# Local attention's rotary step: sines multiplied ahead of the rotation, both parts added in PSUM

### Which function is being tuned?

```python
q = l2norm(q) * qs
k = l2norm(k) * ksc
# rotary_xpos
q = q * cos * scale + rotate_half(q) * sin * scale
k = k * cos / scale + rotate_half(k) * sin / scale
o = local_attention(q, k, v)      # softmax over 2 windows of keys
x = x + o @ wo
```

### What was edited?

The sines are now multiplied onto the cast tile in SBUF, ahead of the rotation. TensorE adds the cosine part (through an identity) and the rotated sine part in one PSUM accumulation, and the last multiplication reads that sum from PSUM. N now goes ahead of R in the steps, the bank is free of R when the last multiplication is done (`qk_l`) instead of the sine multiplication (`u2`), and VectorE's `out` has other places in the steps.

```diff
@@ x_slot
-        return None if m is None else ("R", m)
+        return None if m is None else ("N", m)
     m = chain_unit((a - 1, a, a, a + 1, a + 1)[t])
     if m is not None:
-        return ("RRNRN"[t], m)
+        return ("NNRNR"[t], m)
@@ y_slot
     if w == 0 or t == 0:
         m = chain_unit(a - 1 + t)
-        return None if m is None else ("N", m)
+        return None if m is None else ("R", m)
@@ bank7_free
         if kind == "R":
-            pe.wait_ge(S("u2").h, S("u2").at((l, n)))
+            pe.wait_ge(S("qk_l").h, S("qk_l").at((l, n)))
@@ p_tensor
         elif u == 8:
-            pe.wait_ge(S("u2").h, S("u2").at((l, 2)))
+            pe.wait_ge(S("qk_l").h, S("qk_l").at((l, 2)))
@@ r_tensor
-        pe.wait_ge(S("raw").h, S("raw").at((l, "m", m)))
+        pe.wait_ge(S("u2").h, S("u2").at((l, m)))
         if m >= 3:
             bank7_free(pe, ("R", m))
-        pe.matmul(pb[:, r_bank(m), :], rrs[:, m % 2, :], raw[:, m % 4, :], start=True, stop=True).then_inc(
+        elif m == 2:
+            pe.wait_ge(S("qk_l").h, S("qk_l").at((l, 0)))
+        pe.matmul(pb[:, r_bank(m), :], b.c_id[:], tb[:, m % 4, :], start=True, stop=False)
+        pe.matmul(pb[:, r_bank(m), :], rrs[:, m % 2, :], u2b[m % 2][:], start=False, stop=True).then_inc(
             S("rot_mm").h, S("rot_mm").tick((l, m)))
@@ tensor (N ahead of R for the first three tiles as well)
+        n_tensor(pe, 0)
         r_tensor(pe, 0)
-        n_tensor(pe, 0)
...
@@ scalar (Ln no longer split from its Exp around the next step's exponential)
-            if late is not None:
-                n_ln(sc, late)
...
-            if late is not None:
-                n_root(sc, late)
...
@@ p_vector
-        if m >= 4:
-            ve.wait_ge(S("rot_mm").h, S("rot_mm").at((l, m - 4)))
...
+        if m >= 2:
+            ve.wait_ge(S("rot_mm").h, S("rot_mm").at((l, m - 2)))
         ve.tensor_tensor(tb[:, m % 4, :], raw[:, m % 4, :], rt[:, w, 0 if kind == "Q" else 2, :], ALU.mult).then_inc(
             S("u1").h, S("u1").tick((l, m)))
-
-    def r_vector(ve, m):
-        w = m // 8
-        ve.wait_ge(S("rot_mm").h, S("rot_mm").at((l, m)))
-        ve.tensor_tensor(u2b[m % 2][:], pb[:, r_bank(m), :], rt[:, w, 1 if m % 2 else 3, :], ALU.mult).then_inc(
+        ve.tensor_tensor(u2b[m % 2][:], raw[:, m % 4, :], rt[:, w, 1 if kind == "Q" else 3, :], ALU.mult).then_inc(
             S("u2").h, S("u2").tick((l, m)))
-        ve.wait_ge(S("u2").h, S("u2").at((l, m)))
-        ve.wait_ge(S("u1").h, S("u1").at((l, m)))
-        ve.tensor_tensor(tb[:, m % 4, :], tb[:, m % 4, :], u2b[m % 2][:], ALU.add).then_inc(
-            S("rot").h, S("rot").tick((l, m)))
@@ out_vector
-        ve.wait_ge(S("rot").h, S("rot").at((l, m)))
+        ve.wait_ge(S("rot_mm").h, S("rot_mm").at((l, m)))
...
-        ve.tensor_tensor(qk_dst(m), tb[:, m % 4, :], rb[:, m % 2, :], ALU.mult).then_inc(
+        ve.tensor_tensor(qk_dst(m), pb[:, r_bank(m), :], rb[:, m % 2, :], ALU.mult).then_inc(
             S("qk_l").h, S("qk_l").tick((l, m)))
@@ vector, in each step
             use = x_slot(w, c, t)
+            if late is not None:
+                out_vector(ve, late)
             slot_vector(ve, use)
...
             if p_unit(w, c, t) is not None:
                 p_vector(ve, p_unit(w, c, t))
+            if use is not None and use[0] == "R":
+                out_vector(ve, use[1])
             slot_vector(ve, y_slot(w, c, t))
-            if late is not None:
-                out_vector(ve, late)
-            if use is not None and use[0] == "N":
-                out_vector(ve, use[1])
             use = y_slot(w, c, t)
-            late = use[1] if use is not None and use[0] == "N" else None
+            late = use[1] if use is not None and use[0] == "R" else None
```

More of the change, by code:

```diff
@@ L1525, in tensor @@
         p_tensor(pe, 2)
+        n_tensor(pe, 0)
         r_tensor(pe, 0)
-        n_tensor(pe, 0)
         p_tensor(pe, 3)
+        n_tensor(pe, 1)
         r_tensor(pe, 1)
-        n_tensor(pe, 1)
         for u in range(4, 8):
             p_tensor(pe, u)
+        n_tensor(pe, 2)
         r_tensor(pe, 2)
-        n_tensor(pe, 2)
         s_tensor(pe, 0)
@@ L1593, in scalar @@
             sc.wait_ge(S("gl_neg").h, S("gl_neg").at("all"))
-        late = None
         for g, (w, c, t) in enumerate(STEPS):
-            if late is not None:
-                n_ln(sc, late)
             sc.wait_ge(S("sl_mm").h, S("sl_mm").at((l, g)))
@@ L1614, in scalar @@
                 n_scalar(sc, use[1])
-            use = y_slot(w, c, t)
-            if use is not None and use[0] == "N":
-                late = use[1]
     def cast_vector(ve, w, part):
@@ L1690, in slot_vector @@
     def slot_vector(ve, use):
-        if use is not None and use[0] == "R":
-            r_vector(ve, use[1])
         if use is not None and use[0] == "W":
@@ L1800, in vector @@
         p_vector(ve, 2)
-        r_vector(ve, 0)
         p_vector(ve, 3)
-        r_vector(ve, 1)
         out_vector(ve, 0)
@@ L1808, in vector @@
             p_vector(ve, u)
-        r_vector(ve, 2)
         if l == 0:
```

### Where does the old version spend its time?

How to read it: one execution, slowest core, us unless ns; L and a number is a source line. 1 busy time by engine, 2 the same in 40 slices (tenths; PEclk the granted TensorE clock), 3 DMA queues, 4 the chain that set the end, 5 groups by cost and what they waited for, 6 DMA issues and landing times. The chain is left out here.

```text
span 2242.9 us, 30233 instructions; the slowest of 8 cores (2235.7 to 2242.9 us)
## 1 busy us (share of the span) xinstructions
PE 2084.4 (93%) x9956; PEld 827.2 (37%) x9956; DVE 1045.3 (47%) x1589; ACT 1112.5 (50%) x1248; POOL 108.3 (5%) x183
## 2 busy tenths in 40 slices
PE   5999999999999868998999999998888999999994
PEld 2332223222223323333444444443333444444442
DVE  5323323434355787676225322227678423535436
ACT  3688888999996536655112011105666312123211
POOL 1000000000000000000000011000000000001111
PEclk8999999999999989999999999999999999999997
DMA  9000000110031520002453466340001244547744
GB/s 216 10 10 1 10 11 2 28 48 20 1 132 46 156 91 1 1 1 45 69 101 54 77 113 113 51 88 18 1 1 29 49 77 84 94 77 123 109 77 75
DMA packets 46020, 129.44 MB, mean 58 GB/s; under 512 B 11936, under 2 KB 12192, under 8 KB 44720
## 3 DMA queue, kind: packets, MB, share of 16 engines
q0 software_dynamic: 29248, 90.52, 24.2%
q1 hardware_dynamic: 16624, 36.99, 4.9%
HBM read 193.29 MB, written 17.30 MB: 94 GB/s over the span
## 5 line engine op out<-in xcount | busy, mean ns | idle before, releaser
L855 ACT ACTIVATE arena<-ps,negb 128x1024 bf16<-128x1024 f32 x512 | 553.3, 1116 | 53.4 <-PE ps L745 50.9
L2144 ACT ACTIVATE arena<-ps,s_b1i 128x512 bf16<-128x512 f32 x168 | 115.4, 687 | 440.9 <-PE ps L1962 439.8
L1958 PE MATMUL ps<-arena 128*128 128x512 bf16 x1408 | 332.3, 379 | 1.6 <-DVE arena L2265 1.6
L2265 DVE SCALAR_TENSOR_TENSOR arena<-ps,s_b1i,arena 128x512 bf16<-128x512 f32 (+1 forms) x176 | 132.0, 750 | 405.9 <-ACT arena L2144 400.3
L1962 PE MATMUL ps<-arena 128*128 128x512 bf16 x1344 | 317.5, 379 | 0.0
L1981 PE MATMUL ps<-arena 128*128 128x512 bf16 x1408 | 305.5, 379 | 2.1 <-DVE arena L2265 2.1
L761 PE MATMUL ps<-arena 128*128 128x512 bf16 x1022 | 305.8, 386 | 1.5 <-DVE arena L865 1.0
L745 PE MATMUL ps<-x_res 64*128 64x512 bf16 x1024 | 200.2, 387 | 10.7 <-ACT arena L855 7.0
L1981 PEld LDWEIGHTS ps<-arena 128*128 128x128 bf16 x1408 | 137.5, 98 | 169.0 <-issue 3.8
L1958 PEld LDWEIGHTS ps<-arena 128*128 128x128 bf16 x1408 | 137.4, 98 | 168.7 <-issue 4.4
L1962 PEld LDWEIGHTS ps<-arena 128*128 128x128 bf16 x1344 | 131.5, 98 | 158.6
(11 more groups left out here) (263 smaller groups left out, 2044.2 us busy)
## 6 DMA issues: line engine op xcount, KB each, us to landing
arena<-w1t POOLq DMA_DIRECT2D x84, 512.0 KB, 5.3
arena<-w2t POOLq DMA_DIRECT2D x32, 704.0 KB, 6.8
yT<-x_res SPq DMA_DIRECT2D x8, 1024.0 KB, 4.2
yT<-x_res POOLq DMA_DIRECT2D x28, 256.0 KB, 7.6
arena<-xq SPq DMA_DIRECT2D x3, 2048.0 KB, 16.7
arena<-wkvh POOLq DMA_DIRECT2D x12, 512.0 KB, 7.7
x_res<-xq SPq DMA_DIRECT2D x5, 1024.0 KB, 9.9
x_res<-wqk POOLq DMA_DIRECT2D x8, 512.0 KB, 5.1
```

The source lines that it names most:

```text
L855: sc.activation(pt[:, sl:sl + 2, :], pb[:, 2 * (gi % 2):2 * (gi % 2) + 2, :], AF.Exp, bias=negb[:, gi // 16:gi // 16 + 1], scale=0.125).th ...
L1958: mm = pe.matmul(pb[:, sg, :], w1b[jp][:, ci, 0:128], xh[:, sg, ci, :], start=(ci == 0), stop=(ci == 7))
L2144: sc.activation(gel[:, sg, :], pb[:, 2 + sg, :], AF.Gelu, bias=b.s_b1i[:, l, 2 * j + 1:2 * j + 2]).then_inc(S("gelu").h, S("gelu").tick((l ...
L2265: ve.scalar_tensor_tensor(G[0:n, j, o:o + QB], pb[0:n, sg, :], b.s_b1i[0:n, l, 2 * j:2 * j + 1], gel[0:n, sg, :], ALU.add, ALU.mult).then_inc(
```

### How long did it take before?

| | before |
|---|---|
| time, median of 3 executions | 2244.15 us (2243.25 to 2256.67) |
| profiled execution: time, and span of its slowest core | 2244.45 us, 2242.9 us |
| TensorE (PE) busy | 2084.4 us, 93% |
| VectorE (DVE) busy | 1045.3 us, 47% |
| ScalarE (ACT) busy | 1112.5 us, 50% |
| TensorE's granted clock, slowest core | 0.978 |

### What was predicted before the run?

The prediction took TensorE to bound the local-attention stages: 14 us of matmuls plus bank 7 waits of 43, 29 and 17 us sum to +103 us, less 40 given back, put as +60: 2304 us, range 2268 to 2338.

### Did it help?

Run time went up by 5.8%.

The change made the kernel slower: 2376.5 us against 2244.15 us (medians of undisturbed executions; the program has a slower state now and then, whatever the kernel, which is left out), ratio 1.0581 with a 95% interval of 1.0562 to 1.0599. The forecast was 2304 us, so the direction held and the size did not: 132 us were lost instead of 60.

What follows compares the result with a forecast made beforehand.

Steps and rivals of the forecast that it cites:

- TensorE sets the pace in the windowed attention: Local-attention stages: TensorE busy 46.85 of 50 us, VectorE 35.55, ScalarE 30.09; TensorE's added work and waits decide the time.
- VectorE's saving buys nothing: Local-attention stages: VectorE loses 64 additions of about 0.42 us, 27 us, which by itself shortens nothing.
- the output projection would wait for the bank 16 times: Output projection after a projection, 8 steps a layer: start slips from 889.50 to near 892.3, 16 x 2.7 = 43 us.
- the norm product would wait 46 us: Next norm product: some 1.8 us about 16 times after step-end rotations (29 us), about 1.2 us 14 times in window 0 (17 us).
- 64 matmuls cost 14 us: TensorE gains 64 matmuls at 0.216 us each, the price of projection matmuls: +14 us.
- about 40 us of older waits would be given back: TensorE: 8.4 us norm-product waits, 16.2 us rotation waits and part of the scores' exponential waits return; 40 us taken off.
- The norm product's waits for the sine multiplication: Norm product on TensorE: its waits for the sine multiplication, 8.4 us, are given back.
- 16.2 us of waits for the Ln and the residual addition: Rotation on TensorE: its waits for the Ln and the residual addition, 16.2 us, are given back.
- the sum itself: Whole kernel: added matmuls and bank 7 waits sum to +103 us, less 40 us given back, put down as +60.

### Why was the prediction right in direction and short by over half?

The main cause of the slowdown is that the rotary sum now stays in the one shared PSUM bank until VectorE's last multiplication, which stood in VectorE's list behind the next projection's cast, square and two products. With that multiplication alone moved (ahead of the projection's work in the steps whose rotation stands ahead of the projection, right behind the square in the others) the kernel took 2261 us instead of 2376.5 us, against 2244 us before the change.

- That TensorE sets the pace in the windowed attention, and that VectorE's saving buys nothing: held. VectorE's busy time fell from 1045.3 to 1018.5 us, by the 27 us forecast, and the kernel became 132 us slower.
- That the output projection would wait for the bank 16 times, 2.7 us each, 43 us in all: held. The profile shows 44.8 us in 20 places; 14 of them wait 2.8 to 3.0 us each. With the multiplication ahead of the projection's work, where the rotation stands ahead of it, these waits were 4.7 us.
- That the norm product would wait 46 us (29 behind rotations at a step's end, 17 in window 0): too small. It waited 66.9 us, in 36 places instead of 30. The waits behind rotations at a step's end came to 28 us, near the forecast. Twelve waits in window 0 make 23 us instead of 17. Ten places where the norm product follows a rotation that stood ahead of its projection wait 1.4 to 2.1 us each, 16 us in all, and were not counted.
- That 64 matmuls cost 14 us: probably high as long as the waits are there. Without those of the cosine part the changed kernel was 8.5 us faster (about 2 to 13 by the intervals), and TensorE's idle time grew by 9.2 us: a part of them stood in time that TensorE waited anyway.
- That about 40 us of older waits would be given back: the sum held, its parts only in part, so some luck is in it. The new waits for the bank are 112.8 us (with 1.1 us of the projection's), the idle time grew by 72.8; the difference is 40. The norm product's waits for the sine multiplication went as forecast. But the rotation, which was to lose 16.2 us of waits for the Ln and the residual addition, still waits 7.7 us for the Ln (9.1 before); the rest came from waits that were not named or not sized, as the scores' for the exponentials (11.7 to 4.1 us).
- The step that failed is the sum itself: it priced every matmul at its full-clock 0.216 us and had no term for TensorE's clock. By the measured numbers, 72.8 us of idle time and 13.8 us of added matmuls make 87 us; the other 45 us are the same matmuls at a lower clock. So of the 72 us that the forecast was short, about 45 are the clock and 24 are waits for the bank, 21 of them the norm product's; the last 3 went when a sum of 63 was put down as 60. In a stretch of work behind such a wait the granted clock was 0.50, eight projection matmuls took 3.52 us instead of 1.89, and the mean projection matmul rose from 402 to 462 ns. When the waits were filled with matmuls that nobody reads, the bank being held as long as in the changed kernel, the clock went from 0.96 to 0.98 and 41 us came back. The range, 2268 to 2338 us, was drawn around waits alone and ended 38 us short.

On the clock, the Trainium skill's page "TensorE: Matmul & The Clock Gate", section "Part 1: The HAM clock gate", has the array's clock passed at half rate or in full according to how busy the engine has been; the trace agrees: the granted clock is 0.50 or 1.00, and a value between them stands only in a stretch in which it changed. Its section "A second HAM failure mode: psum-queue depth-cycling" tells of a kernel in which short idle times between groups of matmuls, made by the turn of PSUM banks, cost throughput through that clock; this case agrees, as 41 us came back when the waits on the shared bank were filled.

### What carries over to other kernels?

Before a value is left in a shared PSUM bank to save a copy, follow the bank: who empties it now, what stands ahead of that instruction in its engine's list, and what TensorE has to do next that needs the bank. If a wait appears on an engine that was busy nearly all the time, price it twice, as the wait and as the slower clock of the work behind it; here the second came to more than half of the first (41 to 45 us beside 73). An instruction that frees a scarce bank goes early in its engine's list, ahead of work that only has to be done some time later: putting the last multiplication ahead of the next projection's work, or right behind its square, was worth 115 us here.

### What did the runs show of the hardware?

The granted clock fell to means of 0.85 to 0.87 in two stretches of 50 us in which TensorE was still busy for 36 to 40 us, and no wait for the bank was longer than 3.2 us. After one wait of 2.93 us it went to 0.50, about 1.9 us after the work had started again, and stayed there until that work, a projection of 3.5 us, was done. And matmuls that do nothing but keep TensorE at work can pay: 334 of them, each some 0.216 us in waits that were there anyway, made the kernel 41 us faster.
